# Four x buffers in the layer-norm stage, and one row maximum for each wide score tile in attention

**Trace summary.** One profiled execution on the slowest core, in us unless ns is written; L12 is line 12 of the kernel. 1 busy time (PEld: TensorE's weight loads), 2 busy tenths in 40 slices (PEclk: granted clock), 3 DMA queues, 4 the chain that ended last, 5 costly groups with the idle time before them and its releaser, 6 DMA issues.

```text
span 3074.7 us, 31418 instructions; the slowest of 8 cores (3041.9 to 3074.7 us)
## 1 busy us (share of the span) xinstructions
PE 2459.9 (80%) x12624; PEld 1162.9 (38%) x12624; DVE 960.8 (31%) x1300; ACT 789.1 (26%) x1076; POOL 34.2 (1%) x61
## 2 busy tenths in 40 slices
PE   1256777777777777764555999999999999999998
PEld 0123333333433443332222444444444444444443
DVE  0354333333333333332223222232323222222222
ACT  0233333333333333331000322213030312213130
POOL 0000000000000000000000000000000000000000
PEclk9977999999999999986787999999999999999999
DMA  7744111111111111014342101101010101111012
GB/s 100 152 144 113 21 21 21 21 21 21 21 21 21 26 32 26 1 55 144 124 149 96 52 31 42 41 27 56 11 62 11 61 22 41 42 31 52 21 42 110
DMA packets 30862, 162.06 MB, mean 53 GB/s; under 512 B 2592, under 2 KB 2640, under 8 KB 23296
## 3 DMA queue, kind: packets, MB, share of 16 engines
q0 software_dynamic: 9600, 67.78, 10.4%
q1 hardware_dynamic: 20832, 90.71, 9.0%
q10 hardware_dynamic: 288, 1.57, 0.1%
HBM read 185.74 MB, written 16.78 MB: 66 GB/s over the span
## 4 chain that ended last, share of the span: by engine, by line
PE 70%; DVE 10%; issue 8%; ACT 6%; DMA 3%; another core or an unknown queue 2%; DVEq 0%; ACTq 0%; POOL 0%; POOLq 0%; SPq 0%
PE PB L183 36%; PE PJP L183 14%; PE SC L183 13%; DVE STAT L183 4%; PE TP L183 3%; PE OP L183 3%; DMA WOC<-wo_bf 2%; DVE YS L183 2%; ACT VF L183 1%; ACT PS L183 1%; ACT PT L183 1%; DVE SC L183 1%; DVE PS L183 1%; ACT KS L183 1%
## 5 line engine op out<-in xcount | busy, mean ns | idle before, releaser
L183 PE MATMUL PJP<-XHF,WQKVB 128*128 128x512 bf16 x2048 | 486.1, 392 | 18.9 <-ACT KS L183 15.6
L183 PE MATMUL PB<-YF,GD 128*128 128x512 bf16 x2048 | 456.9, 382 | 21.0 <-DVE YS L183 18.3
L183 PE MATMUL PB<-YF,UD 128*128 128x512 bf16 x2048 | 452.5, 379 | 0.0
L183 PEld LDWEIGHTS PJP<-XHF,WQKVB 128*128 128x128 bf16 x2048 | 205.8, 101 | 275.1 <-issue 64.5
L183 PEld LDWEIGHTS PB<-YF,GD 128*128 128x128 bf16 x2048 | 200.8, 98 | 267.8 <-issue 30.6
L183 DVE SCALAR_TENSOR_TENSOR HBUF<-PB,USC,SIG 128x1024 bf16<-128x1024 f32 x64 | 82.2, 1284 | 681.9 <-PE PB L183 681.9
L183 PEld LDWEIGHTS PB<-YF,UD 128*128 128x128 bf16 x2048 | 200.4, 98 | 241.6
L183 ACT ACTIVATE SIG<-PB,GSC 128x1024 f32<-128x1024 f32 x64 | 71.3, 1114 | 739.4 <-PE PB L183 739.4
L183 PE MATMUL SC<-DDG,HBUF 128*128 128x512 bf16 x1024 | 226.2, 379 | 12.4 <-DVE HBUF L183 12.4
L183 DVE TENSOR_REDUCE STAT<-SC 128x1 f32<-128x256 f32 (+2 forms) x192 | 184.0, 958 | 149.5 <-PE SC L183 135.6
L183 PE MATMUL PB<-DDG,HBUF 128*128 128x512 bf16 x1024 | 226.2, 379 | 0.0
(11 more groups left out here) (69 smaller groups left out, 1639.2 us busy)
## 6 DMA issues: line engine op xcount, KB each, us to landing
GUD<-u_blob SPq DMA_DIRECT2D x62, 768.0 KB, 5.0
WQKVB<-f_blob POOLq DMA_DIRECT2D x16, 1536.0 KB, 12.7
XT<-x_full SPq DMA_DIRECT2D x16, 1024.0 KB, 5.1
WOC<-wo_bf SPq DMA_DIRECT2D x16, 1024.0 KB, 5.7
WOC<-wo_bf POOLq DMA_DIRECT2D x16, 1024.0 KB, 6.0
wo_bf<-f_blob POOLq DMA_DIRECT2D x1, 8192.0 KB, 95.6
XT<-x_q SPq DMA_DIRECT2D x8, 1024.0 KB, 4.8
YS<-x_q POOLq DMA_DIRECT2D x8, 1024.0 KB, 5.3
```

The source lines that it names most:

```text
L183: r = getattr(e, meth)(*args, **kw)
```

**Old kernel.**

| | before |
|---|---|
| time, median of 3 | 3071.98 us |
| profiled execution, its own time | 3076.21 us |
| span of its slowest core (core 0) | 3074.7 us |
| spans of the 8 cores | 3041.9 to 3074.7 us |
| PE / DVE / ACT busy over the span | 80% / 31% / 26% |
| layer-norm stage, first x tile read to last tile written | 93.4 to 273.8 us |
| idle time of DVE until the first and the second x tile landed | 50.11 and 17.05 us |
| landing of the Wo copy after its issue | 95.6 us |
| PE busy and granted clock, 400 to 1200 us (attention) | 78%, 0.92 to 0.94 |
| DVE and ACT busy, 400 to 1200 us | 36%, 36% |

**Computes.**

```python
h = layernorm(x)
kqv = (h @ Wqkv + bqkv).reshape(b, s, 3, 16, 128)
q, k, v = kqv[:, :, 0], kqv[:, :, 1], kqv[:, :, 2]
scores = einsum('bsnh,btnh->bnst', k, q) / sqrt(128)
scores = triu(scores) + -10000.0 * tril(ones, k=-1)
attn = softmax(scores, axis=2)
x = x + einsum('bnkq,bknh->bqnh', attn, v).reshape(b, s, 2048) @ Wo + bo
h = layernorm(x)
x = x + (silu(h @ Wg.T) * (h @ Wu.T)) @ Wd.T   # W = (uint8 - 128) * scale
```

**Patch.** The two x buffers become four. The new two lie where `OS` and `YF` lie later. A tile takes buffer k % 4, and so its load waits for the tile four before it instead of two before it; `XTM` stays at two. In attention the partial maximum over the first columns and the minimum that joined the two parts are gone: for every width VectorE waits for all scores, adds the mask, and takes one maximum over the whole width.

```diff
--- before.py
+++ after.py
@@ -242,7 +242,8 @@
     YF = at("YF", [128, NCH * 1024], BF16, 118)
     BOROW = at("BOROW", [1, 2048], F32, 150)
     DSROW = at("DSROW", [1, 2048], F32, 158)
-    XT = [at(f"XT{i}", [128, 2048], F32, 150 + 8 * i) for i in range(2)]
+    XT = [at("XT0", [128, 2048], F32, 150), at("XT1", [128, 2048], F32, 158),
+          at("XT2", [128, 2048], F32, 118), at("XT3", [128, 2048], F32, 126)]
     XTM = [at(f"XTM{i}", [128, 2048], BF16, 166 + 4 * i) for i in range(2)]
     WQKVB = [at("WQKVB0", [128, 6144], BF16, 178.5),
              at("WQKVB1", [128, 6144], BF16, 150)]
@@ -476,9 +477,9 @@
                        "(p n) -> p n", p=2048),
                    inc="swo", dma=True)
 
-    xt_rel = [bcast_st, bcast_st]
+    xt_rel = [bcast_st, bcast_st, None, None]
     xtm_rel = [None, None]
-    xt_readers = [None, None]
+    xt_readers = [None, None, None, None]
     p.wait("tensor", consts_ev)
     weave = {3: [0], 5: [4], 7: [1], 9: [5], 11: [2], 13: [6], 15: [3, 7]}
     tiles = [("f", i) for i in range(NCH)] + [("q", i) for i in range(QT)]
@@ -501,24 +502,25 @@
 
     for k, (kind, i) in enumerate(tiles):
         par = k % 2
-        p.wait("sync", xt_rel[par])
+        way = k % 4
+        p.wait("sync", xt_rel[way])
         src_hbm = xq_hbm if kind == "q" else x_hbm
-        ev_x = p.op("sync", "dma_start", out=XT[par][:, :],
-                    in_=src_hbm[i * 128:(i + 1) * 128, :], inc=f"sx{par}",
+        ev_x = p.op("sync", "dma_start", out=XT[way][:, :],
+                    in_=src_hbm[i * 128:(i + 1) * 128, :], inc=f"sx{way}",
                     dma=True)
-        mean, rstd, ev_ln = ln_stats(XT[par][:, :], par * 32, ev_x)
+        mean, rstd, ev_ln = ln_stats(XT[way][:, :], par * 32, ev_x)
         p.wait("vector", [ev_ln, xtm_rel[par]])
-        ev_norm = p.op("vector", "tensor_scalar", XTM[par][:, :], XT[par][:, :],
+        ev_norm = p.op("vector", "tensor_scalar", XTM[par][:, :], XT[way][:, :],
                        mean, rstd, op0=ALU.subtract, op1=ALU.mult, inc=SV)
-        xt_rel[par] = [ev_norm]
-        xt_readers[par] = [ev_norm]
+        xt_rel[way] = [ev_norm]
+        xt_readers[way] = [ev_norm]
         if pend is not None:
             do_transposes(pend)
         pend = (kind, i, par, ev_norm)
     do_transposes(pend)
     for u in (8, 9):
         emit_proj_unit(0, u)
-    x_done = xt_readers[0] + xt_readers[1] + xtm_rel
+    x_done = sum((r for r in xt_readers if r), []) + xtm_rel
     xhf_done = xhf_tile_ev[NCH - 1]
     wqkv_extra[1] = x_done
 
@@ -613,44 +615,22 @@
                                   ks_ready[h], q_ready[h]])
             SCV = SC[:, off:off + ext]
             ev_qk = None
-            ev_qk_pre = None
-            pre_w = ext - 512 if j > 3 else 0
             for seg in range(0, ext, 512):
                 seg_w = min(512, ext - seg)
-                last_pre = pre_w and seg + seg_w >= pre_w
-                ev = p.op("tensor", "matmul", SCV[:, seg:seg + seg_w],
-                          QH[par][:, j * 128:(j + 1) * 128],
-                          KS[par][:, seg:seg + seg_w],
-                          start=True, stop=True,
-                          inc=ST if (seg + seg_w >= ext or last_pre)
-                          else None)
-                if last_pre:
-                    ev_qk_pre = ev
-                    pre_w_done, pre_w = pre_w, 0
-                ev_qk = ev
+                ev_qk = p.op("tensor", "matmul", SCV[:, seg:seg + seg_w],
+                             QH[par][:, j * 128:(j + 1) * 128],
+                             KS[par][:, seg:seg + seg_w],
+                             start=True, stop=True,
+                             inc=ST if seg + seg_w >= ext else None)
             ks_rel[par] = ev_qk
             qh_rel[par] = ev_qk
-            if j > 3:
-                tmp0 = STAT[:, sl + 3:sl + 4]
-                p.wait("vector", ev_qk_pre)
-                ev_mx0 = p.op("vector", "reduce_max", tmp0,
-                              SCV[:, 0:pre_w_done], axis=AX,
-                              negate=True, inc=SV)
             p.wait("vector", ev_qk)
             ev_msk = p.op("vector", "tensor_tensor", SCV[:, ext - 256:ext],
                           SCV[:, ext - 256:ext], MASKS[:, j * 256:(j + 1) * 256],
                           ALU.add, inc=SV)
             p.wait("vector", ev_msk)
-            if j > 3:
-                ev_mx1 = p.op("vector", "reduce_max", rinv,
-                              SCV[:, pre_w_done:ext], axis=AX,
-                              negate=True, inc=SV)
-                p.wait("vector", ev_mx1)
-                ev_mx = p.op("vector", "tensor_tensor", mneg, tmp0, rinv,
-                             ALU.min, inc=SV)
-            else:
-                ev_mx = p.op("vector", "reduce_max", mneg, SCV[:, 0:ext],
-                             axis=AX, negate=True, inc=SV)
+            ev_mx = p.op("vector", "reduce_max", mneg, SCV[:, 0:ext], axis=AX,
+                         negate=True, inc=SV)
             pbuf = (h * QT + j) % 2
             p.wait("scalar", [ev_mx, pt_rel[pbuf]])
             ev_exp = p.op("scalar", "activation", PT[pbuf][:, 0:ext],
```

**Forecast.** VectorE was taken to pace normalisation, and the score-to-exponential chain to lie on attention's path. 2 us plus 8 us made 10 off 3072, so 3062 us, 8 in 10 between 3050 and 3073.

**After the run.** The edit hardly moved the run time (-0.45%).

| | before | after |
|---|---|---|
| time, median of 11 runs | 3074.78 us | 3056.92 us |
| ratio of the runs compared, 95% interval | 1 | 0.9955, 0.9943 to 0.9966 |
| spans of the 8 cores in the profiled execution | 3041.9 to 3074.7 us | 3043.7 to 3055.5 us |
| their mean | 3057.2 us | 3049.7 us |
| VectorE's first score operation (attention begins), mean of 8 cores | 289.6 us | 287.4 us |

The kernel is faster by 0.45%, about 14 us. In some executions one die of the chip runs at a lower clock (three of the 11 before, 3233 to 3428 us, and one of the 11 after, 3240 us); the ratio leaves these out, so the gain that it gives is smaller than the difference of the two medians. Two things moved: the mean core gained (2.2 us in the layer-norm stage, 5.9 us in attention by these two traces), and the cores lie closer together, which the slowest core turns into time.

The account below looks back on a forecast made before the run.

Parts of the forecast that it names:

- The first two x tiles come no earlier, only the late waits go, 2 us.: Normalisation stage: only late x waits go, 2.6 us and under 1 us of the 67.9; counted as 2 us.
- A full maximum costs less than two parts and a minimum: 0.1 us less at 1536 and 2048, 0.2 at 1280 and 1792, 10 us in all.: Attention, four of eight query tiles per head: one full maximum shortens the chain, 0.65 us per head, 10 us over 16.
- its strongest case for the other side: Attention at half TensorE clock: 0.1 us lost at 1536 and 2048; first tiles delayed; about 3080 us; slower 0.08.
- Some of it is lost where the projection ends later than the exponential, so 8 of the 10.: Attention: where the projection ends later than the exponential some saving is lost, so 8 us was counted instead of 10.

**Why the prediction was right, and where a term was off.**

The forecast was 3062 us, faster, with 3050 to 3073 as its range; the kernel takes 3056.9 us.

**The main cause** of the gain is the attention edit: with it alone the mean span of the 8 cores fell by 10.3 us and the slowest core by 17.8 us, while the four x buffers alone gave nothing that the time resolves (1.4 us in the mean, ratio 0.9989, 0.9972 to 1.0006). It works by a shorter path from the scores to the exponential, 8.2 us per core over 64 tiles. One more 0.26 us operation on that path, with all else as in the kernel after, took the whole gain away (ratio to before 1.0012).

**"The first two x tiles come no earlier, only the late waits go, 2 us."** Right. VectorE's waits for x tiles were 67.9 us in 3 and 2.6 us in one before and 67.1 us in 2 after, and attention began 2.2 us earlier (2.7 us counted from the first tile on). Where the loads share the DMA engines with the copy of the weights, the first tiles took up to 75.3 us from issue to landing against 4.6 at the least, with the engines 99% busy or more from 60 to 100 us. No run left the copy out, so that it is the copy that holds them up is read from the trace and not tested. The Trainium skill's page DMA: Bandwidth & Descriptors, section Queues, rings and completion order, says that a DMA engine takes turns between the queue rows that it has work for, packet by packet; by that rule a load competes with the copy and is not helped by more loads of its own queue behind it. The traces agree, with 67.9 and 67.1 us.

**"A full maximum costs less than two parts and a minimum: 0.1 us less at 1536 and 2048, 0.2 at 1280 and 1792, 10 us in all."** Right in mechanism, a little high: 0.04 and 0.07 us measured at 1536 and 2048, 0.24 and 0.16 at 1280 and 1792, 8.2 us in all. Where TensorE ran at the full clock (2.4 GHz) the saving was even larger than forecast, 0.14 and 0.17, 0.25 and 0.20 us. Where its clock was low (1.2 GHz) under the scores, the segment that the early part had hidden took longer, and 0.08 us were lost at 1536 and nothing was gained at 2048. The prediction had named just this as its strongest case for the other side and had not put it into the sum. Its working for the widest tile names three gaps of 0.11 us, but its 3.15 us comes out with two, and two is what the trace after has. The maximum over N columns followed the rows of the trace closely: 0.69 us for 512, 1.76 for 1536, and the 2.29 us estimated for 2048 came out at 2.29.

**"Some of it is lost where the projection ends later than the exponential, so 8 of the 10."** The number looked good, but next to nothing is lost there between these two kernels. After the exponential of a wide tile ScalarE had to wait for the projection in 56 of 480 cases before and in 55 after, nearly all of them at width 1536, where only 0.04 us per tile was to be had. How much of the 8.2 us reached attention is known to within 7 to 9 us, so that 8 was near is in part luck.

What can take some of it back is TensorE's clock behind the widest tile of each head. From that tile's exponential to the first one of the next head it takes either 10.45 or 12.15 us. In the granted clock of the windows, the second query projection group ran at 0.68 (partly at 1.2, partly at 2.4 GHz) after TensorE had stood idle for 2.47 us, and took 5.30 us instead of 3.6: the long form. In the short form the low clock fell on the first group, under the wait for the exponential, where most of it was hidden. In the two profiled executions the long form went from 67 to 83 of 120 stretches, 16 x 1.7 / 8 = 3.4 us per core given back. The counts vary, though: 67 and 74 in two traces with the split maximum in all four wide tiles, 75 to 84 in three with the single one. The Trainium skill's page TensorE: Matmul & The Clock Gate, section HAM oscillation, tells of a loop whose waits leave TensorE throttled at the start of each new group, so that the cost is paid once per pass. The traces agree as far as the low clock coming back in each head goes; that it can fall where it is hidden is theirs alone.

**The term that was missing** is the slowest core. The sum was made on one core's rows, and as a sum for the mean it is near: 10 us forecast, 13.2 measured on one chip, give or take 3. The metric is the slowest core, which gained 16.5 us there (17.8 with the single maximum alone), because the gap between it and the mean shrank from 11.4 to 13.4 us before to 6.0 to 8.1 us with the single maximum. Before, one core had the long stretch behind all 15 heads and others behind 3; after, all had it behind 9 to 13. The gap between the cores is low clock: in attention before, the slowest core took 31 us more than the fastest and had 58.8 us more at the low clock, and with half of the low-clock time taken off the 8 cores lie within 5 us. The four buffers alone left the gap at 11.2 us, so it is the attention edit that closes it. Why a core before holds on to one form from head to head, and why a chain that is a little shorter breaks this, stays open: that the counts changed is measured, what sets them is not. With the extra operation nearly every stretch was long (114 of 120) and the cores were even closer, 5.6 us.

**What to carry to other kernels.**

Splitting a reduction to start it early pays only if the producer's time that it hides is longer than what the extra instructions cost; here 0.11 to 0.22 us of scores, at the full clock, were hidden for about 0.33 us of extra steps. More buffers helped here only the waits that came from late issue, not those from full DMA engines: look at when the load was issued, not only at how long it was waited for. And with eight cores under a clock that comes and goes, compare stages by the mean over the cores as well as by the slowest one, since a change can move the gap between them as much as the work.

**What the runs showed of the hardware.**

The row maximum over f32 scores follows a line. These are its groups in the kernel after, attention stage (busy, mean ns of one, idle before):

```profile
L183 DVE TENSOR_REDUCE STAT<-SC 128x1 f32<-128x2048 f32 x16 | 36.7, 2292 | 1.7
...
L183 DVE TENSOR_REDUCE STAT<-SC 128x1 f32<-128x1024 f32 x16 | 19.6, 1225 | 2.0 <-DVE SC L183 0.5
...
L183 DVE TENSOR_REDUCE STAT<-SC 128x1 f32<-128x512 f32 x16 | 11.1, 692 | 1.7
```

From 512 to 1024 it is 533 ns, from 1024 to 2048 it is 1067: 1.04 ns per column and about 0.16 us for the instruction. Each dependent step adds a gap of about 0.1 us beside that. So two maxima and a minimum in place of one maximum cost 0.16 us for the second maximum, 0.16 for the minimum and 0.1 for one more gap, less 0.08 us, because the mask, which did not depend on the partial maximum, began before that had ended (703.81 against 702.13 + 1.76 us): 0.34 us, as measured (3.26 against 2.92).

That the low clock can be in great part free was not expected. Core 0 and core 4 before, in one head with the same instructions and 10.2 us at the low clock each, took 71.7 and 70.2 us from the first exponential to the next head's first; the stretch behind the widest tile was 12.13 us on core 0, where the low clock met the group behind the wait, and 10.45 us on core 4, where it met the group before it.

In attention it is the low clock that tells the cores apart: 139.9 to 198.7 us of it per core before, with attention times of 1092.3 to 1123.3 us for the same program.
